# LN2's statistics and rows behind maxima and fold, LN1's statistics in position 4, a pair's first routed step five positions later

## The edit

`FIRST_STEP` moves the first routed step of the first pair from position 3 of iteration 3 to position 8; as each iteration has twelve routed positions and a pair 24 steps, each later pair whose first step was at position 3 of an odd iteration starts at position 8 of the same one, except the last, which starts at position 4 of iteration 17. The sync engine's `first_tokens` goes to the position before the pair's first step. VectorE takes LN2's statistics in position 0 behind all maxima, and LN2's rows in position 1 behind maxima and fold. LN1's statistics of sequence b + 2 move from position 8 to position 4, but for iteration 0, and GpSimd's `rstd` follows them in the next position.

```diff
--- before.py
+++ after.py
@@ -66,7 +66,7 @@
 ROWS_SLOT = (5, 9)
 QKV_SLOT, V_SLOT = 6, 7
 EXP_GROUPS = {8: 3, 9: 3, 10: 3, 11: 3, 12: 2, 13: 2}
-LN1_STATS, LN1_ROWS, LN1_TURN, LN1_SPLIT = 8, 11, (12, 13), 14
+LN1_ROWS, LN1_TURN, LN1_SPLIT = 11, (12, 13), 14
 TAIL, PROJ = 14, 15
 STACK_SLOT = (11, 14)
 
@@ -76,7 +76,7 @@
 TILE_MAX = 48
 PAIR_STEPS = TILE_MAX // 2
 SHARED_POS = range(4, 8)
-FIRST_STEP = (3, 3)
+FIRST_STEP = (3, 8)
 HIN, YST = 2, 2
 GATHERS = PT * TOPK
 GROUPS_G = 4 * TOPK
@@ -91,6 +91,11 @@
 
 
     return (4, 5, 8, 9, 11, 11, 12, 13) if b < NB else (3, 4, 4, 5, 7, 7, 8, 9)
+
+
+def first_stats(b):
+
+    return 4 if b else 8
 
 
 def second_norm(b):
@@ -541,10 +546,10 @@
             def iteration(b):
                 attends, more = b < NB, b + 1 < NB
                 for e in range(POS):
-                    if b % 2 and b >= FIRST_STEP[0] and b // 2 - 1 < NPAIR and e == FIRST_STEP[1] - 1:
-                        first_tokens(b // 2 - 1)
                     turned = routed_next(b, e)
                     if turned is not None:
+                        if turned % PAIR_STEPS == 0:
+                            first_tokens(turned // PAIR_STEPS)
                         load_tokens(turned + HIN)
                     if e == 0:
                         if b == 0:
@@ -736,7 +741,7 @@
                 for e in range(POS):
                     if 1 <= b <= NB and e == 0:
                         rstd(b - 1, s_ln2, ve2, rstd2, s_rstd2)
-                    if e == LN1_STATS + 1 and b + 2 < NB:
+                    if e == first_stats(b) + 1 and b + 2 < NB:
                         rstd(b + 2, s_ln1, ve1, rstd1, s_rstd1)
                     if e == 2 and b == 0:
                         rstd(1, s_ln1, ve1, rstd1, s_rstd1)
@@ -1683,8 +1688,6 @@
                     if e == V_SLOT and attends:
                         fold(b, last_fold, (2, 3, 4))
                         split_maxima(b, 1)
-                    if 1 <= b <= NB and e == second_norm(b)[0] and e:
-                        second_rows(b - 1)
                     for k in items[0:1]:
                         maximum(b, k)
                     for quad in early:
@@ -1699,17 +1702,17 @@
                         maxima_out(b, ROWS_SLOT.index(e))
                     if e == idx_at and routes is not None:
                         ranks_out(routes)
+                    for k in items[1:]:
+                        maximum(b, k)
                     if 1 <= b <= NB and e == 0:
                         dve.wait_ge(s_rs, 2 * b)
                         ln_stats(b - 1, xa, st2, mv2, ve2, s_ln2)
-                        if second_norm(b)[0] == 0:
-                            second_rows(b - 1)
-                    for k in items[1:]:
-                        maximum(b, k)
                     if attends and e - 1 in folded and e - 1 != last_fold:
                         fold(b, e - 1)
                         if e == 3:
                             split_maxima(b, 0)
+                    if 1 <= b <= NB and e == second_norm(b)[0]:
+                        second_rows(b - 1)
                     for quad in late:
                         norm(b, quad)
                     if 1 <= b <= NB and e == router_a:
@@ -1733,7 +1736,7 @@
                     if e == wk_at and routes is not None:
                         slot_weights(routes)
                     if b + 2 < NB:
-                        if e == LN1_STATS:
+                        if e == first_stats(b):
                             dve.wait_ge(s_xln, 16 * b + 48)
                             ln_stats(b + 2, xl, st1, mv1, ve1, s_ln1)
                     if b == 0:
```

## The program it belongs to

```python
def _L0_attn_ref(x, qkv_w, qkv_b, proj_w, proj_b):      # 16 heads of 16, rotary q and k
    ...
    attn = jnp.einsum('bhnd,bhmd->bhnm', q, k) * scale
    attn = jax.nn.softmax(attn, axis=-1)
    out = jnp.einsum('bhnm,bhmd->bhnd', attn, v)
    out = out.transpose(0, 2, 1, 3).reshape(B, N, C)
    return out @ proj_w.T + proj_b

def _L0_ffn_ref(...):                                   # 16 experts, 4 for each token
    topk_idx, topk_weight = _gate(x, gate_kernel, gate_bias)
    onehot = (topk_idx[:, :, None] == jnp.arange(E)[None, None, :]).astype(topk_weight.dtype)
    combine = jnp.einsum('nke,nk->ne', onehot, topk_weight)
    g = jnp.einsum('nh,ehm->enm', x, w_gate)
    u = jnp.einsum('nh,ehm->enm', x, w_up)
    inter = jax.nn.silu(g) * u
    y_e = jnp.einsum('enm,emh->enh', inter, w_down)
    y = jnp.einsum('ne,enh->nh', combine, y_e)
    shared = jnp.dot(jax.nn.silu(jnp.dot(x, sw_gate)) * jnp.dot(x, sw_up), sw_down)
    return (y + shared).reshape(orig_shape)
...
h = _layernorm(x, axis=-1) * (1 + ca) + sa
x = x + ga * _L0_attn_ref(h, ...)
h = _layernorm(x, axis=-1) * (1 + cb) + sb
x = x + gb * _L0_ffn_ref(h, ...)
```

## Where the time went without the edit

| what | value |
|---|---|
| time, median of 3 runs | 2412.97 us (2412.55 to 2420.02) |
| the profiled execution's own time | 2403.25 us |
| its span | 2401.3 us |
| TensorE matmuls busy | 2026.7 us (84%) |
| VectorE busy | 1603.6 us (67%) |
| ScalarE busy | 1356.7 us (56%) |
| GpSimd busy | 1093.2 us (46%) |
| DMA | 128 GB/s over the span |

### One profiled run, no edit

The page is one execution under the profiler, slowest core; times in us unless marked ns, Lnnn a source line. Parts: engine busy times, 40 slices in busy tenths (PEclk is TensorE's granted clock), DMA queues, the critical chain, the costliest instruction groups (busy, mean ns, idle before and its releaser), DMA issues. The chain is left out here.

```text
span 2401.3 us, 34271 instructions
## 1 busy us (share of the span) xinstructions
PE 2026.7 (84%) x10096; PEld 1133.4 (47%) x10112; DVE 1603.6 (67%) x3213; ACT 1356.7 (56%) x2419; POOL 1093.2 (46%) x964
## 2 busy tenths in 40 slices
PE   4587887798989888998989888898889998897980
PEld 3123242455455545555455545555455545455660
DVE  5547585747667786768767686758767686646542
ACT  1465656566766666666666656666666666651110
POOL 1011125200436556273726466273736456737676
PEclk8598988899999999999999999999999999999995
DMA  2747506152544637272644537271544537334664
GB/s 90 181 95 243 99 23 143 58 132 69 146 143 118 157 96 197 76 185 73 167 130 138 142 93 196 75 195 63 159 138 120 147 93 200 102 107 141 188 170 96
DMA packets 229406, 311.23 MB, mean 130 GB/s; under 512 B 28513, under 2 KB 205025, under 8 KB 222321
## 3 DMA queue, kind: packets, MB, share of 16 engines
q1 hardware_dynamic: 143728, 183.18, 28.7%
q0 software_dynamic: 33280, 75.53, 11.7%
q10 hardware_dynamic: 52224, 50.34, 6.5%
HBM read 169.95 MB, written 138.48 MB: 128 GB/s over the span
## 5 line engine op out<-in xcount | busy, mean ns | idle before, releaser
L836 ACT ACTIVATE pt<-S 128x512 f32<-128x512 f32 x1024 | 548.3, 602 | 88.4 <-PE S L1125 75.5
L823 ACT ACTIVATE pt<-S 128x1024 bf16<-128x1024 f32 x384 | 386.0, 1027 | 122.7 <-PE S L1101 111.2
L1101 PE MATMUL S<-ks,qs 96*128 96x512 bf16 x1024 | 316.9, 415 | 126.1 <-DVE mx L1366 56.9
L1125 PE MATMUL S<-qs,ks 98*128 98x512 bf16 x1024 | 325.2, 392 | 38.1 <-ACT pt L836 24.5
L978 PE MATMUL GU<-w_s,hT 128*128 x1376 | 344.8, 395 | 11.7 <-ACT hT L790 7.9
L618 POOL TENSOR_TENSOR pt<-pt,parts 128x512 f32<-128x512 f32 x32 | 42.0, 1312 | 629.4 <-ACT parts L859 629.4
L647 POOL DMA_INDIRECT hs<-rows,idx x256 | 260.1, 1016 | 140.0 <-issue 74.8
L1381 DVE TENSOR_TENSOR pt<-pt 128x2048 bf16<-128x2048 bf16 (+3 forms) x384 | 306.4, 798 | 9.3
L1317 DVE SCALAR_TENSOR_TENSOR ff<-ff,GU 128x256 f32<-128x256 f32 x234 | 97.7, 418 | 294.0 <-ACT ff L783 293.1
L978 PEld LDWEIGHTS GU<-w_s,hT 128*128 128x128 f32 x1376 | 265.0, 197 | 59.3 <-issue 21.7
L1137 PE MATMUL S<-pt,v_s 128*32 128x512 f32 x2048 | 282.9, 624 | 0.0
(11 more groups left out here) (190 smaller groups left out, 3184.3 us busy)
## 6 DMA issues: line engine op xcount, KB each, us to landing
hin<-hs SPq DMA_DIRECT2D x192, 256.0 KB
ys<-yst ACTq DMA_DIRECT2D x192, 256.0 KB
part_rows<-parts SPq DMA_DIRECT2D x64, 384.0 KB, 2.6
qs<-part_rows SPq DMA_DIRECT2D x192, 128.0 KB
ks<-part_rows SPq DMA_DIRECT2D x192, 128.0 KB
hs<-yst SPq DMA_DIRECT2D x8, 1536.0 KB, 13.5
xl<-x SPq DMA_DIRECT2D x16, 512.0 KB, 4.1
xa<-x SPq DMA_DIRECT2D x16, 512.0 KB, 3.9
```

The lines of the kernel that those rows point to most:

```text
L823: act.activation(tiles_b[e % 2][:, 2 * j:2 * j + 2, :], S4[:, lo:lo + 2, :], ACT.Copy).then_inc(s_ra, 1)
L836: act.activation(pt[:, g % 2, j, :], S[s % 3], ACT.Exp, scale=SM_SCALE).then_inc(s_ex, 1)
L1101: mm = pe.matmul(banks[j], qs[0:ROWS, h, q * P:(q + 1) * P], ks[0:ROWS, h, :], start=True, stop=True)
L1125: pe.matmul(S[s % 3], ks[0:ROWS + SHIFT_ROWS, h, kt * P:(kt + 1) * P], qs[0:ROWS + SHIFT_ROWS, h, :], start=True, stop=True).then_inc(s_st, 1)
```

## Forecast, written ahead of the run

TensorE was taken to bound the kernel where the change acts. The terms 32 + 18 + 8 - 4 = 54 us off 2413 gave 2359 us, between 2335 and 2392.

## Timing with the edit

Faster: a run takes 3.6% less time than it did.

The changed kernel takes 2328.07 us (median of 4 runs, 2312.9 to 2339.35) against 2414.76 us before; the ratio is 0.9635, with a 95% interval of 0.9589 to 0.9681. The profiled execution took 2336.45 us, one of the longer ones, with a span of 2334.5 us; the profiled execution before, with 2403.25 us, was shorter than every other run of that kernel.

The account below looks back on a forecast made before the run.

Parts of the forecast that it names:

- First tokens, forecast 32 us: At each pair's first routed step, TensorE's 36.2 us in 8 waits would mostly vanish five positions later: about 32 us gained.
- LN2, forecast 18 us: Positions 0 and 1: LN2's work leaves the path between maxima, about 30 of 56.9 us of waits; 18 us counted.
- ScalarE's copies are the next limit there: At the maxima of positions 0 and 1, ScalarE's copies, already 41.0 us in 85 waits, would limit the gain to 18 us.
- LN1, forecast 8 us: LN1's statistics leaving position 8 would cut a third of TensorE's 23.0 us of waits for the gated product: 8 us.
- they fall into VectorE's idle time: In position 4, LN1's statistics would fill VectorE's idle 3.22 us before the next gated product.
- The charge of 4 us for the late LN2 rows: LN2's rows finish some 5 us later in position 1 and may delay TensorE's transposes in position 2: 4 us lost.
- The way to the other side: Late rows and early statistics each stop TensorE 2 us or more, copies retake the gain: near 2425 us; slower, chance 0.06.

## Review

### Why the prediction was wrong

**The main cause.** TensorE's waits for the first tokens went almost whole and those for the maxima by more than half, little of it came back elsewhere, and matmuls behind vanished waits ran at the upper clock. The two profiled executions, whose spans differ by 66.8 us, show the account: 31.8 us less waiting for first tokens, 33.9 us less for maxima with only 3.9 us given back to ScalarE's copies, and matmuls 15.7 us shorter at a mean granted clock of 0.939 instead of 0.932, against 8.5 us more waiting for the gated product and the transposed maxima, where iteration 1 alone added 11.2 us. The forecast had 32 us for the tokens, 18 us for the maxima, since it let ScalarE's copies take 12 of 30 us back, and 8 us for LN1, less 4 us for late rows; it put the shorter matmuls at nothing. By the medians, the pair's first step later, alone, gave 46.7 us, LN2's order on top of it 29.2 us, and LN1's move on top of both 12.5 us. Each of these differences is taken from the kernel one step earlier, so that they add up to the whole is no check of them, and the last is not clear of the scatter.

**First tokens, forecast 32 us: the mechanism was right, the size too small.** TensorE's waits for the first tokens fell from 36.2 to 4.4 us, as forecast, but the first step moved alone gave 46.7 us (33 to 54 us by its interval), 7.0 us in an odd iteration on average, where 5.2 us of such waits had stood. After a wait of 5.03 us the granted clock stood at 0.50, the 1.2 GHz level, where it had been at 1.00 before it, and the work behind ran slow: four transposes took 1.12 instead of 0.60 us, and a stretch of work that takes 2.40 us at the upper clock took 4.58 us. The Trainium skill, "TensorE: Matmul & The Clock Gate", section "What's actually happening", says that an idle TensorE is held at 1.2 GHz until activity releases it; by that rule a long wait costs more than its length, and the trace agrees with the 0.50 behind 5.03 us of waiting. The term left this out.

**LN2, forecast 18 us: the maxima's waits were read rightly, and the step that failed is "ScalarE's copies are the next limit there".** TensorE's waits for maxima fell by 33.9 us (56.9 to 23.0), while those for ScalarE's copies rose by 3.9 us only. LN2's move was worth 29.2 us on top of the first step's. Moved alone, it was worth 19.2 us, since the wait for the first tokens grew from 36.2 to 64.5 us: GpSimd computes `rstd` from these statistics ahead of the last scatters. This coupling was not in the forecast. The two parts together gain 75.9 us by the medians, some 10 us more than 46.7 and 19.2 us apart; that is within the scatter of single runs, but the odd iterations show it: LN2's order took 1.8 us off each with the first step moved, and nothing without.

**LN1, forecast 8 us: the term was taken from the wrong waits.** The forecast took it from TensorE's waits for the gated product, which stayed (23.0 before, 25.4 us after): of the 15 waits before, ten stand ahead of the statistics of their iteration and the other five (11.2 us) behind the last statistics of all. The statistics did delay the next step's gated product, but TensorE's turn of it also needs the copy of the transposed maxima, which VectorE makes later still in position 9, and it was this copy that it waited for, in another row (14.6 us before) that the forecast did not count. With first step and LN2 moved, TensorE waited 20.9 us for that copy with the statistics in position 8, and 4.4 us with them in position 4 from iteration 2 on, where the kernel was 21.7 us faster; moved so in the kernel before, alone, they gave 21.3 us. Part of the fall from 20.9 to 4.4 us, and so of the 21.7 us, is luck: a small router operation ahead of the copy was held up for 5.74 us in three of four places in the first trace and in none of the second (3.53 us instead). With a hold of 5.74 us in both, the wait was 4.64 us with the statistics behind it and 2.71 us without. The 21.3 us have no such help in their traces: one of the four holds was long before, and two were with the statistics moved. The change as made keeps less of it: in iteration 1 the statistics wait 12.20 us for their input, whose load stands on the sync queue behind eight transfers that clear the routed rows and whose issue took 32.58 us; TensorE then waited 11.2 us for the copy of the transposed maxima. Iteration 1 grew from 109.3 to 121.5 us, and with only iterations 0 and 1 left in position 8 it took 108.5 us and the kernel 2318.93 us. In the other iterations VectorE did not wait for that input; "they fall into VectorE's idle time" left out when the input arrives in iteration 1.

**The charge of 4 us for the late LN2 rows** did not come: TensorE's list has no wait for them, and in the iteration looked at they end 2.25 us before they are turned.

**The way to the other side**, slower by giving the time in front of the maxima back to ScalarE's copies while late rows and early statistics stop TensorE in all sequences, had the same flaw as the LN2 term: the copies took 3.9 us, no wait for the rows came, and the early statistics waited for their input in iteration 1 alone.

What stays open is why single executions of the changed kernel differ by 26 us (2312.9 to 2339.35). The held router operation may be part of it: with no statistics behind it, the way from the gate and up product before it to the next took 14.4 to 15.0 us at a hold of 5.74 us and 8.4 to 10.4 us at one of 3.53 us, in up to four places of an execution. No run here varied the holds by themselves.

### What to carry to other kernels

Price a wait of TensorE by the time from before it until the clock is back, not by its own length: here a wait of 5.03 us cost 2.2 us more behind it. Before an operation that starts a chain (statistics, then `rstd`, then scatter, then load) is moved later, follow the chain to the engine that waits at its end; here, moving that end later too freed the gain in the odd iterations. An operation moved earlier is checked against its input's load in every iteration, the unusual first ones above all: one iteration cost 12.2 us.

### What the runs showed of the hardware

A VectorE operation on 128 x 16 elements, 0.17 us elsewhere, took 5.74 us while GpSimd ran four subtractions with no gap between them, and 3.53 us where GpSimd paused 0.30 us behind the second one. Both times it ended 0.04 us after a GpSimd operation ended (870.76 against 870.72 us, 862.04 against 862.00 us). In the seven traces it was held so 28 times, 10 times for 5.74 or 5.75 us and 18 times for 3.53 or 3.54 us, each time until within 0.05 us of the end of a subtraction. The Trainium skill, "SBUF — State Buffer", section "Who interferes with whom", says that a VectorE instruction with two inputs in SBUF contends with a GpSimd instruction that reads SBUF. Both hold of these two, and the trace agrees in the ends; it was not tested by taking GpSimd's work away. So a VectorE operation of an unusual length may be a wait, and is read beside GpSimd's timeline.
